# Final sums loaded after the tiles that hold rows, three chunks added on TensorE, fewer products of ones ahead of the count

**Profiler page.** The page is one execution under the profiler, slowest core; times in us unless marked ns, Lnnn a source line. Parts: engine busy times, 40 slices in busy tenths (PEclk is TensorE's granted clock), DMA queues, the critical chain, the costliest instruction groups (busy, mean ns, idle before and its releaser), DMA issues.

```text
span 319.5 us, 9805 instructions
## 1 busy us (share of the span) xinstructions
PE 276.4 (86%) x2923; PEld 229.9 (72%) x2923; DVE 269.5 (84%) x949; ACT 214.6 (67%) x671; POOL 203.9 (64%) x230
## 2 busy tenths in 40 slices
PE   3789999999999999698799999999999999997000
PEld 2356776766767776443789999999999999996000
DVE  7679999999999999953699999999888888886084
ACT  2557888888888876432567878787878787875000
POOL 6877787655555666675566667666577777777200
PEclk9999999999999999979999999999999999999655
DMA  3676766556555112225815432233332333200399
GB/s 88 216 277 206 278 239 192 192 186 204 186 183 185 50 52 60 70 82 110 325 41 124 110 99 61 55 89 99 80 89 66 93 86 86 74 7 1 110 392 285
DMA packets 33922, 43.37 MB, mean 136 GB/s; under 512 B 6545, under 2 KB 27298, under 8 KB 31952
## 3 DMA queue, kind: packets, MB, share of 16 engines
q10 hardware_dynamic: 5712, 18.09, 16.2%
q1 hardware_dynamic: 21872, 11.89, 14.7%
q0 software_dynamic: 6288, 12.78, 12.1%
HBM read 27.87 MB, written 14.78 MB: 133 GB/s over the span
## 4 chain that ended last, share of the span: by engine, by line
PE 60%; DVE 26%; issue 6%; DMA 3%; ACT 2%; ACTq 1%; POOLq 1%; POOL 1%; DVEq 0%
PE bank L1484 13%; PE sc_all L1464 12%; PE sc_all L1468 12%; DVE work L883 3%; PE sc_all L1232 3%; PE bank L1448 3%; DVE st L840 2%; PE sc_all L1251 2%; DMA wgu_sb<-expert_rows 2%; DVE work L854 2%; PE bank L1299 2%; PE bank L1274 2%; DVE aog L903 2%; PE bank L1304 2%; DVE h L918 1%
## 5 line engine op out<-in xcount | busy, mean ns | idle before, releaser
L527 POOL DMA_INDIRECT expert_rows<-work x95 | 99.7, 1049 | 41.2 <-issue 23.8
L486 POOL DMA_INDIRECT dispatched_rows<-rr,slot x64 | 63.8, 997 | 38.9 <-DVE slot L989 22.3
L1176 DVE SCALAR_TENSOR_TENSOR work<-sc_all,wcur,work 128x128 f32<-128x128 f32 x190 | 57.9, 346 | 17.3 <-PE sc_all L1468 15.4
L719 ACT ACTIVATE work<-sc_all,wcur 128x128 f32<-128x128 f32 x190 | 59.3, 363 | 4.6 <-PE sc_all L1464 2.5
L1484 PE MATMUL bank<-wd_sb,work 128*128 x380 | 58.4, 276 | 2.0 <-DVE work L1176 2.0
L1464 PE MATMUL sc_all<-work,wcur 128*128 128x128 f32 x380 | 58.0, 275 | 1.8 <-DVE wcur L1167 1.8
L1468 PE MATMUL sc_all<-work,wcur 128*128 128x128 f32 x380 | 58.0, 275 | 0.0
L726 ACT ACTIVATE work<-bank,work 128x128 f32<-128x128 f32 x95 | 34.9, 367 | 28.7 <-PE bank L1484 28.7
L1484 PEld LDWEIGHTS bank<-wd_sb,work 128*128 128x128 f32 x380 | 50.0, 192 | 2.9 <-issue 2.9
L1464 PEld LDWEIGHTS sc_all<-work,wcur 128*128 128x128 f32 x380 | 50.0, 192 | 2.0 <-issue 2.0
L1468 PEld LDWEIGHTS sc_all<-work,wcur 128*128 128x128 f32 x380 | 50.1, 192 | 0.0
(11 more groups left out here) (200 smaller groups left out, 503.3 us busy)
## 6 DMA issues: line engine op xcount, KB each, us to landing
wgu_sb<-wgu ACTq DMA_DIRECT2D x8, 1032.0 KB
work<-dispatched_rows SPq DMA_DIRECT2D x95, 65.0 KB, 1.9
wd_sb<-wd ACTq DMA_DIRECT2D x4, 1024.0 KB
rr<-rr SPq DMA_DIRECT2D x16, 128.0 KB, 2.3
bd_sb<-bd ACTq DMA_DIRECT2D x2, 1024.0 KB, 5.0
wgu_sb<-expert_rows SPq DMA_DIRECT2D x8, 256.0 KB, 7.2
wgu_sb<-expert_rows ACTq DMA_DIRECT2D x8, 256.0 KB, 8.3
expert_rows<-work POOLq DMA_INDIRECT x95, 2.4
```

The source lines that it names most:

```text
L486: pool.indirect_dma_start(xs_dram, bass.IndirectOffsetOnAxis(ap=slot[:, u % BUFS, k, s:s + 1], axis=0), rr[:, u % BUFS, k, s, :], None).th ...
L527: pool.indirect_dma_start(y_dram, bass.IndirectOffsetOnAxis(ap=xs[:, r, D + 1:D + 2].bitcast(U32), axis=0), ysb[:, j % Y, :], None, bounds ...
L719: nc.scalar.activation(sg[:, r, q * P:(q + 1) * P], g_ps[r][:, q * P:(q + 1) * P], ACT.Silu, bias=wcur[:, j % WB, 2 * FF + q:2 * FF + q + ...
L1176: V.scalar_tensor_tensor(out=hh[:, r, q * P:(q + 1) * P], in0=u_ps[r][:, q * P:(q + 1) * P], scalar=wcur[:, j % WB, 2 * FF + 2 + q:2 * FF ...
```

**Starting point.**

| | us |
|---|---|
| median of 3 runs | 320.07 (319.87 to 320.17) |
| profiled execution, its own time | 321.26 |
| its span | 319.5 |
| TensorE busy | 276.4 (86%) |
| VectorE busy | 269.5 (84%) |
| ScalarE busy | 214.6 (67%) |
| GpSimd busy | 203.9 (64%) |
| DMA from issue to landing, loads of the sums (SyncE, ScalarE) | 7.2, 8.3 |

**Task.**

```python
h = (W.T[ids] + b) * sqrt(128)
h = h + attention(layernorm(h))            # cumulative kv memory, 8 heads
x = layernorm(h).reshape(-1, 128)          # 4096 rows
probs = softmax(x @ Wgate + bgate)         # 32 experts
router_w, sel = top_k(probs, 2)
comb = (one_hot(sel, 32) * router_w[..., None]).sum(axis=1)
for e in range(32):
    y = (silu(x @ Wg[e] + bg[e]) * (x @ Wu[e] + bu[e])) @ Wd[e] + bd[e]
    acc += comb[:, e:e+1] * y
out = h + acc
```

**Patch.** The loads of the final sums wait, per semaphore of the scatters, for a value computed on the chip: `ring_w[r]` is 16 times the number of tiles with rows that used buffer `r` (the count of such tiles plus 15 - r, with the low four bits cleared). SyncE issues all sixteen loads, where ScalarE issued eight. TensorE sums chunks 1, 4 and 6 as products with the identity, accumulated in PSUM; ScalarE copies them out and stores them. VectorE keeps five chunks. The products of ones in the steps of the unit loop past the fourth behind the last unit are gone (and two in the fourth); four stand behind the count's products instead. VectorE copies the first expert's weights ahead of the count's chain, not behind it.

```diff
+        ON_PE = (1, 4, 6)
+        ON_DVE = [c for c in range(SEQS // CB) if c not in ON_PE]
...
+            real = [sp.value_load(ring_w[0:1, r:r + 1], min_val=16 * (TOP * TOK // P // R), max_val=16 * uses(0))
+                    for r in range(R)]
+            for r in range(R):
+                sp.wait_ge(y_out[r], real[r])
+            for c in range(SEQS // CB):
+                sp.wait_ge(loaded[c], 16 * uses(c))
+                sp.dma_start(ya[:, c * CB:(c + 1) * CB, :], y_t[:, 0, c * CB:(c + 1) * CB, :]).then_inc(loaded[c], 16)
+                sp.dma_start(yb[:, c * CB:(c + 1) * CB, :], y_t[:, 1, c * CB:(c + 1) * CB, :]).then_inc(loaded[c], 16)
+            for i, c in enumerate(ON_DVE):
+                sp.wait_ge(sum_ready, i + 1)
+                sp.dma_start(out_t[:, c * CB:(c + 1) * CB, :], yb[:, c * CB:(c + 1) * CB, :]).then_inc(stored, 16)
             for r in range(R):
                 sp.wait_ge(y_out[r], 16 * uses(r))
-            sp.wait_ge(gu_made, TILES)
-            for c in range(SEQS // CB):
-                sp.dma_start(ya[:, c * CB:(c + 1) * CB, :], y_t[:, 0, c * CB:(c + 1) * CB, :]).then_inc(loaded[c], 16)
-            for c in range(1, SEQS // CB, 2):
-                sp.wait_ge(sum_ready, c + 1)
-                sp.dma_start(out_t[:, c * CB:(c + 1) * CB, :], yb[:, c * CB:(c + 1) * CB, :]).then_inc(stored, 16)
...
-            for r in range(R):
-                act.wait_ge(y_out[r], 16 * uses(r))
-            act.wait_ge(gu_made, TILES)
-            for c in range(SEQS // CB):
-                act.dma_start(yb[:, c * CB:(c + 1) * CB, :], y_t[:, 1, c * CB:(c + 1) * CB, :]).then_inc(loaded[c], 16)
-            for c in range(0, SEQS // CB, 2):
-                act.wait_ge(sum_ready, c + 1)
+            for i, c in enumerate(ON_PE):
+                act.wait_ge(pe_sum_made, i + 1)
+                A(yb[:, c * CB:(c + 1) * CB, :].rearrange("p t d -> p (t d)"), bank[i][:], ACT.Copy).then_inc(pe_sum_ready, 1)
+                act.wait_ge(pe_sum_ready, i + 1)
                 act.dma_start(out_t[:, c * CB:(c + 1) * CB, :], yb[:, c * CB:(c + 1) * CB, :]).then_inc(stored, 16)
...
+                link(V.tensor_scalar(ring_f[:], iota_e[0:1, 0:R], -1.0, float(R - 1), ALU.mult, ALU.add))
...
+            dve.wait_ge(early_ready, 2)
+            e = [expert_of(0), expert_of(1)]
+            dve.wait_ge(experts_in, 16 * 12)
+            copy_weights(0, e[0])
+
             dve.wait_ge(cnt_made, 1)
...
+            def real_tiles():
+
+                after(step_of(V.tensor_scalar(ring_i[:], ring_f[:], endt[0:1, E - 1:E], None, ALU.add)))
+                step_of(V.tensor_scalar(ring_w[:], ring_i[:], SKIP - R, None, ALU.bitwise_and))
...
-            dve.wait_ge(early_ready, 2)
-            e = [expert_of(0)]
-            dve.wait_ge(experts_in, 16 * 12)
             dve.wait_ge(bd_in, 16 * 2)
-            copy_weights(0, e[0])
-            e.append(expert_of(1))
...
+                if j == 5:
+                    real_tiles()
...
-            for c in range(SEQS // CB):
+            for i, c in enumerate(ON_DVE):
                 q = slice(c * CB, (c + 1) * CB)
                 dve.wait_ge(loaded[c], 16 * uses(c) + 16 * TOP)
                 V.tensor_tensor(ya[:, q, :], ya[:, q, :], h2[:, q, :], ALU.add).then_inc(sum1_ready, 1)
-                dve.wait_ge(sum1_ready, c + 1)
+                dve.wait_ge(sum1_ready, i + 1)
                 V.tensor_tensor(yb[:, q, :], ya[:, q, :], yb[:, q, :], ALU.add).then_inc(sum_ready, 1)
...
-                if t > UNITS:
+                if UNITS < t <= UNITS + 4:
                     keep_busy(bank[6] if t == UNITS + 1 else bank[3], 4)
...
-                if t > UNITS:
+                if UNITS < t <= UNITS + 4:
                     keep_busy(bank[6] if t == UNITS + 1 else bank[3], 3)
...
-                if t > UNITS:
+                if UNITS < t < UNITS + 4:
                     keep_busy(bank[6] if t == UNITS + 1 else bank[3], 2)
...
             totals()
+            keep_busy(bank[3], 4)
...
+            for i, c in enumerate(ON_PE):
+                pe.wait_ge(loaded[c], 16 * uses(c) + 16 * TOP)
+                for k, src in enumerate((ya, yb, h2)):
+                    ins = M(bank[i][:], ident[:], src[:, c * CB:(c + 1) * CB, :].rearrange("p t d -> p (t d)"),
+                            start=(k == 0), stop=(k == 2))
+                ins.then_inc(pe_sum_made, 1)
```

**Estimate beforehand.** TensorE was taken to bound the tile phase, with nothing overlapping behind it. Saving 12.8 us at the end and 3.7 at the front puts the end at 303.0 against 319.5; plus 0.6 gives 303.6 us, range 299.5 to 308.

**Outcome.** The kernel now needs 4.1% less time.

| | before | after |
|---|---|---|
| median | 320.12 us | 306.88 us |
| lowest and highest of 4 runs | 319.87 to 321.86 | 306.07 to 308.75 |
| ratio, 95% interval | | 0.9586 (0.9559 to 0.9614) |
| span of the profiled execution | 319.5 us | 307.0 us |
| its own time | 321.26 us | 308.75 us |

The change makes the kernel 13.2 us faster. The forecast was 303.6 us with a range of 299.5 to 308; the time lies inside, 3.3 us above the forecast. About 2.2 us of that distance is a step that the prediction left out, and it is the main thing to learn here. The profiled execution after the change was the slowest of the four (308.75 us, the others 306.07 to 306.97), so differences read from its trace are not the differences of the medians.

What follows compares the result with a forecast made beforehand.

Steps and rivals of the forecast that it cites:

- the loads can start near 277 us, and are in by 291: End of the tile phase: sums' loads start near 281, 277 after the front's shift, take 13 us, are in by 291.
- The rival, that the loads' rate holds the sums back wherever they start: Sums' loads, rival of a follow-up: read counts early, loads start earlier but stretch, time within 1 us of 306.9; no chance given.
- 0.6 us between span and time: Whole kernel: 0.6 us added to the forecast span's end, 303.0, to give the time, 303.6 us.
- about 80 tiles hold rows: Tile phase: an estimate that about 80 of the 95 tiles hold rows, from sixteen scatters in flight behind the last row load.
- the first tile starts 3.7 us earlier, all on the path: Front of the tile phase: without 20 products of ones the first tile starts near 148.3, not 152.06, 3.7 us less.
- TensorE takes three chunks, so VectorE's part shrinks to 6.7 us: Final sums: VectorE adds five chunks in 6.7 us, to 297.7; TensorE adds three, nine products in 8.1 us, to 298.
- What was named as a risk: Tile phase: the granted clock after fewer products of ones, and one queue carrying all sixteen loads, could widen the forecast.

**Why the prediction was right in its size and wrong in some of its steps.**

**The main cause.** The kernel became 13.2 us faster (306.88 us against 320.12) mainly because the loads of the final sums start while TensorE still works on tiles that hold no rows. With the new front, all sixteen loads on SyncE and VectorE adding alone, loads that wait for all 95 tiles gave 318.45 us, and loads that wait only for the tiles with rows 306.76 us: 11.7 us. The front of the tile phase (fewer products of ones ahead of the count, the first copy of weights ahead of the count's chain) is worth about 3 us (309.98 with the old front, 306.88 with the new). The three chunks on TensorE are worth nothing in this kernel (306.76 without them). The parts add to 14.8, more than 13.2. Of the rest, 0.4 us is that the kernel before took 320.56 us beside these runs, not 320.12. The likeliest place of the other 1 us, seen but not isolated, is that SyncE issues all the loads and most of the stores (all of them where VectorE adds alone): with the new front and the loads behind all tiles the kernel was only 2.1 us faster than before, not 3.

**Step: the loads can start near 277 us, and are in by 291.** This failed. The prediction took the start from the last row load and the landing of the last tile with rows, and added the 13 us that the loads took before (which makes 290, not 291). It did not price the statement that stands between: sixteen reads of a count into SyncE's registers, 0.55 us each, 9 us in a row, from 274.8 to 283.7 us. They stand behind the last row load, because that is their place in SyncE's program, although VectorE had written the counts at 160.2 us, 114 us earlier. The first load of the sums went out at 284.55, and TensorE waited 1.17 and 1.37 us for loads between its chunks. With the same sixteen reads moved between the row loads of tiles 40 to 55, where SyncE waits anyway (27.3 us of waits at 180 to 240 us, 16.5 with the reads there), the first load went out at 278.57, TensorE's waits were gone, and the kernel took 304.65 us. That is 2.2 of the 3.3 us between the forecast, 303.6 us, and the time (2.8 by the ratios). The rival, that the loads' rate holds the sums back wherever they start, fell with that run.

**Step: 0.6 us between span and time.** This term was mis-sized, and that accounts for the other 1.1 us. The 0.6 is the distance from the span of the profiled execution, 319.5, to the median of other executions, 320.07; that execution's own time was 321.26, 1.76 us over its span. After the change it is the same (308.75 against 307.0). With the counts read early the span was 303.2 us, where 303.0 was forecast, and the time of that execution 304.96.

**Step: about 80 tiles hold rows.** It was 83: with the counts read early the loads were issued 2.25 us behind the thirteenth scatter from the end, the last that moved data. The earliest start is 278.6 us, not 277, and that costs little, as the products of the sums then wait for no load.

**Step: the first tile starts 3.7 us earlier, all on the path.** At the first tile it was 3.9 us (148.15 against 152.06), but the sum behind the 3.7 was right by luck. It puts the count's chain, 1 us, ahead of the first tile. In the changed kernel that chain comes behind the first copy of weights (copy from 147.58 to 148.01, chain from 148.01), and the tile at 148.15 doesn't wait for it. What filled the place is that VectorE was free at 146.9, not 146.3, and needed 0.7 us, not 0.4, from there to the copy.

"All on the path" failed. At tile 7 the gate product starts at 162.86 instead of 165.46 and at the last product of the phase the distance is still 2.6 us (290.41 against 293.01). Over the traces of five kernels with the new front and two with the old one it is 3.8 us at the first tile and 3.0 at tile 7 and at the last product, and putting the front back cost 3.1 us. So the loss lies in the first eight tiles. There TensorE waits for VectorE (waits of 0.74, 0.81, 0.38 and 0.42 us after, 0.56, 0.83 and 0.34 before), whose steps for the list of tiles lie between its gates. The new front starts the tiles earlier, makes those steps no shorter, and puts the count's chain among the first tiles. Which of these steps takes how much was not isolated. A gain ahead of a stage reaches its end whole only if the stage's first tiles wait for nothing else.

**Step: TensorE takes three chunks, so VectorE's part shrinks to 6.7 us.** The durations were right: with the counts read early, and so all loads in place, nine products took 7.9 us, 8.1 forecast, and five chunks on VectorE 6.7. But in the changed kernel the split is worth nothing: it turned the end from VectorE's adds into TensorE's products, a copy and a store. While loads were late, both ways ended at the same time: TensorE's last product at 302.1 with a copy behind it to 302.7, VectorE alone at 302.4. With the counts read early the split was worth 1.1 us by the medians (304.65 against 305.77) and 1.8 by the ratios.

**What was named as a risk.** The granted clock fell in the products of ones, to 0.50 at 140 to 142 us. It did so before the change too (0.50 at 138 to 140 us, 0.71 in the window behind), and two of the other traces with the new front do not show it (1.00 from 134 to 146 us), so it is no effect of the change. From 144 us on it was 1.00 through all tiles and sums: fewer such products did not cost the tile phase its clock. A page of the Trainium skill, DMA: Bandwidth & Descriptors, section Issuing engines are not separate DMA queues, says that starting DMAs from several engines saves only the sequencers' time. The traces do not settle whether this holds here. With the loads behind all tiles, one queue moved 298 GB/s over 6 us, and before the change two queues 357 GB/s over 5 us (the first store among the loads). But the same single queue moved 398 GB/s right behind that, at 304 to 308 us, and with early counts 343 GB/s at 280 to 290 us, so a limit of one queue is not shown. The time on the sequencer is seen: SyncE alone issued the sixteen loads in 8.7 us (295.65 to 304.4), where before two engines took 4.0 and 4.2 us for eight each.

**What to carry to other kernels.**

A wait on a computed value costs the loads into registers ahead of it (here 0.55 us each on SyncE), and they run where the statement stands in the engine's program: read such values once they are known, in a place where the engine waits anyway. Ask of an offload (here adds moved to TensorE) what releases the last piece, because dividing work that waits for data gained nothing here until the data was early. Where a grid is padded to its worst case, the tail behind the last real tile is free room for the next stage: here 12 empty tiles of 1.45 us, 17 us, and that overlap was most of the gain. Before a span is turned into a time, take both from the same execution.

**What the runs showed that was not expected.**

GpSimd and VectorE trade delays in the tile phase. The copies of weights near its end (minimum, median and maximum in ns, first and last start), first before the change:

```profile
L1167 DVE COPY wcur<-wgu_sb x14: 420/422/425, 270.1 to 289.0; 128x516 f32 x14
```

and after it:

```profile
L1130 DVE COPY wcur<-wgu_sb x12: 420/640/672, 270.4 to 286.4; 128x516 f32 x12
```

A copy and a scatter in the timelines of VectorE and GpSimd of the same stretch, before the change:

```profile
284.61 0.42 DVE L1167 COPY wcur<-wgu_sb 128x516 f32 x1
...
284.74 1.15 POOL L527 DMA_INDIRECT expert_rows<-work  x1 [0.30 <-DVE work L1182]
```

and after it:

```profile
284.32 0.98 POOL L537 DMA_INDIRECT expert_rows<-work  x1 [0.47 <-issue]
...
284.91 0.64 DVE L1130 COPY wcur<-wgu_sb 128x516 f32 x1
```

In this stretch the same copy takes 422 ns in one kernel and 640 in the other, and the scatter 1.15 us and 0.98: whoever starts first runs at its own pace, and the other is longer by about 0.2 us. It is not a mark of one kernel: both forms occur in both tile phases (a copy is 473 ns on average before and 491 after at 200 to 270 us), and which comes when was not explained. The Trainium skill, SBUF — State Buffer, section Who interferes with whom, states an exclusive lock on a port pair that the two engines share, with issue order deciding who blocks; the trace agrees in who is delayed (640 against 422 ns, 0.98 against 1.15 us). TensorE was busy without a gap in both stretches, so the 0.2 us per tile cost it nothing.
